# Moving a layer norm from VectorE to ScalarE in an attention pipeline, and its moments three units later

**Profiler page.** One profiled execution on the slowest core, in us unless ns is written; L12 is line 12 of the kernel. 1 busy time (PEld: TensorE's weight loads), 2 busy tenths in 40 slices (PEclk: granted clock), 3 DMA queues, 4 the chain that ended last, 5 costly groups with the idle time before them and its releaser, 6 DMA issues.

```text
span 1044.0 us, 26850 instructions
## 1 busy us (share of the span) xinstructions
PE 939.9 (90%) x7515; PEld 691.4 (66%) x7515; DVE 713.3 (68%) x1842; ACT 568.2 (54%) x1276; POOL 375.3 (36%) x537
## 2 busy tenths in 40 slices
PE   5578999999998787979999899999799999999996
PEld 4223445445454344857887698888588888888885
DVE  5676778888877725646886666777457667667753
ACT  2126565565655565324543665767346666666653
POOL 5310212445445263132420443445223443433342
PEclk9879999999999999989999999999999999999998
DMA  4553324263552042137654553555214544535232
GB/s 148 139 107 73 104 73 105 82 183 98 132 152 85 24 159 66 62 127 273 218 196 131 152 135 48 140 134 143 41 34 132 143 91 98 138 49 142 44 54 42
DMA packets 107927, 117.34 MB, mean 112 GB/s; under 512 B 20396, under 2 KB 99960, under 8 KB 107648
## 3 DMA queue, kind: packets, MB, share of 16 engines
q1 hardware_dynamic: 87168, 67.97, 23.5%
q0 software_dynamic: 20064, 47.20, 18.1%
q10 hardware_dynamic: 560, 0.53, 0.1%
HBM read 73.91 MB, written 38.87 MB: 108 GB/s over the span
## 4 chain that ended last, share of the span: by engine, by line
PE 42%; DMA 5%; issue 4%; DVE 2%; ACT 1%; DVEq 1%; SPq 0%; POOL 0%; ACTq 0%; POOLq 0%
PE ff_psH L2316 25%; PE ff_psY L2343 14%; DMA ff_xrow<-expert_in 2%; PE ff_psX L2270 2%; PE ff_psH L2285 2%; DVE ff_actf L2569 1%; DMA ff_xrow<-xn 1%; PE ff_psY L2300 1%; DMA ff_x<-out_dram 1%; DMA expert_in<-ff_zeros 1%; DVE ff_actl L2562 1%; ACT ff_gel L2410 0%; DMA out_dram<-ff_x 0%; POOL out_dram L2251 0%; SPq L1982 0%
## 5 line engine op out<-in xcount | busy, mean ns | idle before, releaser
L2316 PE MATMUL ff_psH<-xh,ff_wx 128*128 128x256 f16 (+1 forms) x1776 | 270.6, 264 | 14.5 <-issue 10.4
L2316 PE MATMUL ff_psH<-xl,ff_wx 128*128 128x256 f16 (+1 forms) x888 | 218.1, 264 | 0.0
L1126 DVE TENSOR_REDUCE fast_negm<-fast_psS 128x2 f32<-128x512 f32 x256 | 168.2, 685 | 68.4 <-PE fast_psS L514 67.3
L886 ACT ACTIVATE fast_PT<-fast_psT 128x512 f32<-128x512 f32 x256 | 147.1, 596 | 104.3 <-PE fast_psT L546 104.2
L2251 POOL DMA_INDIRECT out_dram<-ff_ysc,ff_trow x78 | 124.4, 1595 | 200.1 <-ACT ff_ysc L2458 184.6
L2316 PEld LDWEIGHTS ff_psH<-xh,ff_wx 128*128 128x128 f16 x1776 | 167.4, 99 | 36.6 <-issue 14.8
L2569 DVE SCALAR_TENSOR_TENSOR ff_actf<-ff_psH,ff_b1T,ff_gel 128x256 f32<-128x256 f32 (+1 forms) x234 | 105.5, 453 | 102.6 <-ACT ff_gel L2410 100.8
L2410 ACT ACTIVATE ff_gel<-ff_psH,ff_b1T 128x256 f32<-128x256 f32 (+1 forms) x234 | 104.6, 450 | 81.5 <-PE ff_psH L2316 66.7
L2343 PE MATMUL ff_psY<-ff_wx,ff_acth 128*128 128x256 f16 x792 | 132.4, 273 | 0.9 <-DVE ff_actl L2562 0.7
L514 PE MATMUL fast_psS<-fast_Kz,fast_Qs 128*128 128x512 f16 x256 | 100.5, 397 | 32.4 <-DVE fast_negm L1126 23.6
L2405 ACT ACTIVATE ff_acth<-ff_actf 128x256 f16<-128x256 f32 (+1 forms) x282 | 110.5, 392 | 32.8 <-DVE ff_actf L2569 31.2
(11 more groups left out here) (276 smaller groups left out, 1678.7 us busy)
## 6 DMA issues: line engine op xcount, KB each, us to landing
ff_st<-in_L_ffn_We_dram POOLq DMA_DIRECT2D x12, 1536.0 KB, 8.5
ff_xrow<-expert_in SPq DMA_DIRECT2D x41, 256.0 KB
ff_st<-in_L_ffn_We_dram POOLq DMA_DIRECT2D x12, 768.0 KB, 10.0
fast_Qs<-qstk SPq DMA_DIRECT2D x48, 128.0 KB
fast_xbuf<-in_x_dram SPq DMA_DIRECT2D x8, 512.0 KB, 5.2
fast_words<-in_mask_BxSxS_bk_dram SPq DMA_DIRECT2D x8, 512.0 KB
fast_xres<-in_x_dram SPq DMA_DIRECT2D x8, 512.0 KB, 4.0
out_dram<-fast_x1s SPq DMA_DIRECT2D x8, 512.0 KB, 5.2
```

The costliest lines, as they stand in the source:

```text
L886: nc.scalar.activation(PT[:, n % NPT, :], psT[n % 2][:], ACT.Exp).then_inc(sem["exp_done"], 1)
L1126: nc.vector.tensor_reduce(negm[:, two(b), t, 2 * p:2 * p + 2], src, AX.X, ALU.max, negate=True).then_inc(sem["max_done"], 1)
L2316: mm = nc.tensor.matmul(psH[j % stage.banks][:, (half + 1) * NB - rows:(half + 1) * NB], a[:, dt, lo:lo + P], x[:, dt, NB - rows:], start= ...
```

**Timings so far.**

| what | value |
|---|---|
| time, median of 3 runs | 1055.14 us (1048.85 to 1058.56) |
| profiled execution: its own time, its span | 1045.75 us, 1044.0 us |
| busy in the span: PE / DVE / ACT / POOL | 90% / 68% / 54% / 36% |
| slot 3, 200 to 244 us: PE / DVE / ACT / POOL busy | 40.88 / 35.94 / 25.07 / 20.35 us |
| slot 4, 244 to 287 us: PE / DVE / ACT / POOL busy | 40.74 / 36.27 / 24.90 / 20.29 us |
| experts, 455 to 1044 us: PE / DVE / ACT busy | 550.34 / 388.94 / 337.65 us |
| 90 to 400 us: PE score matmuls (L514) waited for row maxima | 14.1 us in 24 waits |
| 90 to 400 us: VectorE row maxima (L1126) waited for scores | 52.6 us in 79 waits |
| one norm operation of `ln1` (DVE, 128x256) | 417 ns, four for a batch |
| one statistics / one aggregate operation (DVE) | 411 / 157 ns, four each for a batch |
| the four operations of the mask check (DVE) | 216, 260, 228, 425 ns |

**Task.**

```python
def _layernorm(x, axis=-1, eps=1e-05):
    m = jnp.mean(x, axis=axis, keepdims=True)
    v = jnp.var(x, axis=axis, keepdims=True)
    return (x - m) / jnp.sqrt(v + eps)

# attention: x_q = layernorm(x), x_k = x_v = ctx
Q = einsum(x_q, Wq) + bq;  K = einsum(x_k, Wk) + bk;  V = einsum(x_v, Wv) + bv
scores = where(attn_mask, -inf, (Q @ K) * scale)
out = (softmax(scores) @ V) @ Wo + bo
x = x + out
x = x + ffn(layernorm(x))      # shared expert, and 2 of 12 experts for each row
```

**Patch.** The moments of batch b+3 move from unit 3 to unit 6 of slot b on VectorE, and the mask check from unit 6 to unit 3. For batches 3 to 7 the norm is no longer made on VectorE as (x - mean) * rstd in unit 5, but on ScalarE as Identity(x * rstd + nmean), between the exponentials 21 and 22 of slot b (unit 7). GpSimd forms nmean = -mean * rstd with two more operations behind `rstd1`, and both stand after the third pair of row scatters of the slot. Batches 0 to 2 keep their norm on VectorE.

```diff
@@ -55,7 +55,7 @@
             xn2_ready=1, xn2_saved=16, acc_done=1, x1_saved=16, x2T_mm=2, x2_set=2, r_mm=1, rt_link=5,
             picks_ready=1, rank_mm=1, place_link=5, scattered=16 * 2 * QT, rows_out=1, ratio=1, meta_link=2, meta=2,
             words_loaded=32, summed=QT - 1, odd_link=2,
-            odd_last=1, worst=1, began=1, zeroed=buffers, cleared=1 if masked else 2 * buffers, extras=16 * 2 * (buffers + max(buffers, c)) if masked else 0)
+            odd_last=1, worst=1, began=1, nm_link=1, nmean=1, zeroed=buffers, cleared=1 if masked else 2 * buffers, extras=16 * 2 * (buffers + max(buffers, c)) if masked else 0)
         if before is None:
             self.passed = ctx.enter_context(nc.semaphore(f"{name}_passed"))
             self.sem = {n: ctx.enter_context(nc.semaphore(f"{name}_{n}")) for n in self.per}
@@ -106,6 +106,7 @@
     stats = sb("stats", [P, QT, 6], FP32)
     mv = sb("mv", [P, QT, 2], FP32)
     rstd = sb("rstd", [P, QT], FP32)
+    nmean = sb("nmean", [P, QT], FP32)
     xT = sb("xT", [P, DT, TQ], FP32)
     qh = sb("qh", [P, DT, TQ], FP16)
     ql = sb("ql", [P, DT, TQ], FP16)
@@ -848,6 +849,13 @@
         def copy_T(what, dst, b, dt, done):
             nc.scalar.activation(dst[:, dt, :], psM[bank_at(f"{what}{dt}", b)][:], ACT.Copy).then_inc(sem[done], 1)
 
+        def ln1(b):
+            until(act, "nmean", b - 2)
+            until(act, "xT_mm", of("xT_mm", b, 0))
+            for t in range(QT):
+                ins = nc.scalar.activation(xn[:, t, :], xbuf[:, t, :], ACT.Identity, scale=rstd[:, t:t + 1], bias=nmean[:, t:t + 1])
+            ins.then_inc(sem["xn_ready"], 1)
+
         def set_xT(b, dt):
             until(act, "q_mm", of("q_mm", b, 0))
             until(act, "xT_mm", of("xT_mm", b, dt + 1))
@@ -988,6 +996,8 @@
             if b == B - 1:
                 split_high(1)
             exp(b, 20, 21)
+            if real(b + 3):
+                ln1(b + 3)
             if b == B - 1:
                 split_high(2)
             exp(b, 22)
@@ -1288,8 +1298,8 @@
                 normalised_out(b - 1, 2)
             one_maximum()
             one_maximum()
-            if real(b + 3):
-                ln1_moments(b + 3)
+            if real(b):
+                odd_keys(b)
             rest()
 
             begin(4)
@@ -1308,16 +1318,11 @@
             one_maximum()
             if real(b + 2):
                 k_low(b + 2, 0)
-            one_maximum()
+            rest()
+
+            begin(6)
             if real(b + 3):
-                ln1(b + 3)
-            rest()
-
-            begin(6)
-            one_maximum()
-            one_maximum()
-            if real(b):
-                odd_keys(b)
+                ln1_moments(b + 3)
             rest()
 
             begin(7)
@@ -1516,6 +1521,12 @@
         def rstd1(b):
             rstd_of(b, mv, "ln1_link", rstd, "rstd1", "ve1")
 
+        def mean_of(b):
+            until(pool, "rstd1", of("rstd1", b, 1))
+            nc.gpsimd.tensor_tensor(nmean[:], mv[:, :, 0], rstd[:], ALU.mult).then_inc(sem["nm_link"], 1)
+            until(pool, "nm_link", b - 2)
+            nc.gpsimd.tensor_scalar(nmean[:], nmean[:], -1.0, None, ALU.mult).then_inc(sem["nmean"], 1)
+
         def rstd2_(b):
             rstd_of(b, mv2, "ln2_link", rstd2, "rstd2", "ve2")
 
@@ -1581,14 +1592,16 @@
             rows_of_two(0)
             if real(b):
                 sum_words(b)
-            if real(b + 3):
-                rstd1(b + 3)
             if real(b - 2):
                 keep_x1(b - 2)
             rows_of_two(1)
             if real(b - 1):
                 res_bias(b - 1)
             rows_of_two(2, 11)
+            if real(b + 3):
+                rstd1(b + 3)
+                if b >= 0:
+                    mean_of(b + 3)
             rows_of_two(3, 17)
 
         constants()
```

**Outcome.** About level: a run takes 0.49% less time than it did.

The kernel took 1046.63 us after the change (median of 19 runs, 1043.46 to 1049.72) against 1051.08 us before in the same series (19 runs): a ratio of 0.9951, interval 0.9933 to 0.9969. That is 4.45 us by the medians; forecast were 3 us. (The 1055 us from which the forecast started were the median of three of those 19 runs, 4 us above the median of all.)

What follows compares the result with a forecast made beforehand. TensorE was taken as the nearly always busy engine in slots 0 to 4, VectorE counting only where scores wait. Net 1.0 - 0.2 - 0.2 = 0.6 us a slot, 3 us over five: 1055 to about 1052 us, range 1045 to 1059.

Steps and rivals of the forecast that it cites:

- the norm off VectorE: Unit 5 of slots 0 to 4: taking the four norm operations (1.58 us) off VectorE gains TensorE 1.0 us per slot.
- the exchange of moments and mask check: Units 3 and 6: the two only change places, charged 0.2 us a slot in the net sum.
- the norm on ScalarE: Unit 7: four 128x256 operations, about 1.7 us per slot, mostly fitting in ScalarE's idle time; 0.2 us charged.
- the moments in unit 6: Ahead of unit 6's first maximum, slightly longer than the mask check, they should cost about 0.3 us more there.
- gave back 0.1 in unit 3: Unit 3, which the moments leave and the mask check enters, should give back about 0.1 us.
- The 0.60 us that the forecast read behind the mask check: Unit 6: the waiting that the mask check was said to cost before the change, 0.60 us.
- two waits of 0.35 and 0.63 us: Unit 5: waits of the scores behind the four norm operations, counted as 1.0 us of TensorE per slot.
- The idle time of 1.69 us: Unit 7: ScalarE idle 1.69 us before an exponential, said to take in most of the norm's 1.7 us.
- That GpSimd would be in time: Slot 3's word sums done at 199.4 us, before unit 3's moments at 203.7; new mean has more than a unit.
- The way to a slower kernel: ScalarE reaches the norm before the mean, or 1.7 us stay exposed: 1.4 us a slot, 1062 us; slower by over 1% 0.07.

**Why the time came out near the forecast, though its main steps were off.**

The forecast was 3 us less; 4.45 us less were measured. A slot is one batch's turn in the attention pipeline, about 43 us in eight units; in it a score matmul on TensorE must wait when VectorE has not yet taken the row maximum that frees one of the two score banks. The gain is in these slots, as forecast, but its main cause is another: the place of the moments. That the sum came out near is luck: for a slot the forecast was +1.0 us for the norm off VectorE, -0.2 for the exchange of moments and mask check and -0.2 for the norm on ScalarE, and a regular slot showed +0.58, +0.78 and -0.41.

1. Main cause: the moments of the norm moved from the middle of unit 3, where a score matmul waited 0.85 us behind them, to the head of unit 6, where none waits; the mask check went the other way. The exchange is worth 0.78 us of the 0.94 us that a regular slot gained (0.52 in unit 3, 0.26 in unit 6). Three runs show it. With moments and check left in their old places and the norm on ScalarE alone, the time was 0.9994 of before (0.9970 to 1.0018), a regular slot gained 0.18 us, and the five slots took 213.80 us against 209.26 with the exchange as well. With the exchange, but the norm kept on VectorE at the end of the slot, the time was 0.9964 of before and the five slots took 209.07 us, as with the change itself (209.26). With the moments in unit 6, but behind two row maxima, unit 6 grew from 5.30 to 6.07 us and the slot gained only 0.19 us. The mask check was not moved by itself; its share is read from the waits behind it (0.34 us in unit 3, 0.26 us in unit 6).

2. Why the head of unit 6: there TensorE has pieces of the output projection (four matmuls, 1.03 us) and of the weighted sum (1.07 us) between the scores, and two score banks to fill, so the 1.8 us of the moments pass before a third score is due. In the middle of the unit three scores follow each other closely, and the third waits.

3. The forecast charged 0.3 us for the moments in unit 6 and gave back 0.1 in unit 3. They were -0.26 and -0.52. The step that failed: it priced a block by its length, and not by how many scores come due while it runs. The moments (1.81 us) are longer than the mask check (1.14 us in a regular slot), and yet they cost more than the check in unit 3 (0.85 us of waiting against 0.34) and less in unit 6 (none against 0.26). The 0.85 us stood in the trace of the kernel before, in slot 3 as in slot 2, and were left out of the sum. The 0.60 us that the forecast read behind the mask check came from the slowest slot, where the check took 1.50 us, with a gap of 0.46 us beside a row scatter on GpSimd; what made the gap was not tried.

4. The forecast counted 1.0 us for the norm leaving VectorE's unit 5, as the sum of two waits of 0.35 and 0.63 us. It was 0.58 in a regular slot, and 0.79 in slot 3, from which the forecast had read its waits. The first wait did not belong to the norm: the score was held by a row maximum that stood ahead of the norm, and after the change that wait is still 0.35 us. A wait printed next to a block in the order of time is not yet a wait behind it.

5. The norm on ScalarE was sized at 1.7 us, of which 0.2 would show. It took 2.07 us, and 0.41 us showed in slots 1 to 4, 1.52 us in slot 0; with a quarter of the norm on ScalarE units 7 and 0 took 8.22 us again, and 7.41 against 7.36 us in slot 0. The idle time of 1.69 us that was to take it stood before exponential 20 of the slot's 32; the norm was put between exponentials 21 and 22, and there ScalarE had been idle for 0.94 us. The size was taken from operations with one per-partition operand (0.84 us for two); the norm has two, scale and bias. The Trainium skill, page "ScalarE: Activation LUTs", section "What ACT_TABLE_LOAD costs", gives 186 ns + 0.833 ns per element, about 93 ns for each such operand and about 93 ns of overlap; an estimate by that is 2.06 us for the four, and the trace agrees with 2.07.

6. That GpSimd would be in time held where it counted: in slot 3 the word sums were ready 4 us before the mask check (197.35 and 201.40 us), and the negated mean 3.7 us before the norm. In the last slot, where the check now stands earlier too, it waited 1.42 us for the word sums; there are no row maxima behind it there, and VectorE was idle for 3.39 us soon after. The way to a slower kernel, ScalarE blocking its exponentials behind the norm, did happen, but with 0.41 us a slot and not 1.7 (1.52 us in slot 0 alone). The Trainium skill, page "PSUM — Partial Sum Buffer", section "Engine vs sequencer instructions", says that the queues of ScalarE, VectorE and GpSimd are strictly first in, first out; the trace agrees: the exponential behind the norm started at 182.13 us, when the norm, begun at 180.17 and 2.07 us long, was ending, though its score had been there since 181.17.

The sum in rows: slots 1 and 2 gained 0.94 us each (-0.52 - 0.58 - 0.26 + 0.41, and rounding), slot 3 2.15 us and slot 4 0.75 us. Slots 3 and 4 are regular after the change (42.97 us each), and were not before (45.12 and 43.72 us); what made them irregular was not tried. The four places gave -0.51 - 1.29 - 0.40 + 1.52 = -0.68 us in slot 0, which as a whole took 0.20 us more: its unit 1 was 0.88 us longer, at a granted clock of 0.74 against 0.89. The forecast placed the change in slots 0 to 4, but the mask check moved in slots 5 to 7 too, where no moments make room for it in unit 3: units 3 and 6 together took 0.03 us more in slot 5 and 0.62 us more in slot 6.

So moving the norm from VectorE to ScalarE was by itself worth little: in a regular slot 0.58 us won in unit 5 and 0.41 us paid in units 7 and 0, in slot 0 1.29 us won and 1.52 us paid. What it won in unit 5 it won by leaving that place: with the norm at the end of the slot on VectorE unit 5 shrank by the same 0.58 us.

**What to carry to other kernels.**

In a pipeline with two banks between two in-order engines, price an extra block by the consumers that come due while it runs, at the very place where it stands; moving 1.8 us of work by two row maxima cost as much here (0.77 us a slot) as the whole exchange had gained (0.78 us). Before crediting a wait to a block, look at what ended just before the waiting instruction started. And before moving work to another engine, try it in another place on its own.

**What the runs showed of the hardware.**

The last operation of the mask check, a 128x256 VectorE operation with two inputs in SBUF, takes 425 ns on average before the change; in slot 2 of the kernel with a quarter of the norm it took 990 ns, while GpSimd began its four additions. Timeline of that kernel, with the wait that followed:

```profile
156.88 2.95 POOL L1475 TENSOR_TENSOR fast_xres<-fast_xres,bo 128x256 f32<-128x256 f32 x4 [4.25 <-DMA fast_xres<-in_x_dram]
156.89 0.99 DVE L1245 TENSOR_TENSOR fast_worst<-fast_worst,fast_diff 128x256 int32<-128x256 int32 x1
...
158.66 0.39 PE L515 MATMUL fast_psS<-fast_Kz,fast_Qs 128*128 128x512 f16 x1 [0.91 <-DVE fast_negm L1136]
```

Unit 3 of that slot took 5.42 us instead of 4.85. The same is seen in the last slot of four traces: the operation took 845 to 853 ns where it began 0.15 to 0.16 us behind an addition of GpSimd. Timeline of the kernel after:

```profile
369.68 2.97 POOL L1482 TENSOR_TENSOR fast_x1s<-fast_xres,bs 128x256 f32<-128x256 f32 x4
...
371.22 0.85 DVE L1245 TENSOR_TENSOR fast_worst<-fast_worst,fast_diff 128x256 int32<-128x256 int32 x1
```

Where VectorE's operation had begun first it kept its time: 426 and 424 ns in two places where an addition began 0.22 to 0.23 us behind it, and the addition took 776 and 787 ns there, against some 720. Beside a row scatter of GpSimd it kept 424 to 426 ns. The Trainium skill, page "GPSIMD Engine Reference", section "1. Specifications", says that GpSimd shares SBUF interfaces with VectorE and contends with VectorE operations that have two SBUF inputs; the traces agree in these places, and it was not tried by itself.
